# Second expert layer: a plain put per choice, stationary gate/up weights, weights reloaded for tiles of dynamic owner

## Chip, cores and metric

One NeuronCore of a Trainium2 chip runs the kernel. The metric is the device time of one execution in microseconds (us), median of the runs shown.

## The reference, cut to what matters

Four layers in a row, each added to the residual `x` (4 x 256 tokens of 256 features, f32): a state-space layer, an expert layer (8 experts, 2 chosen per token), attention, and a second expert layer. Only this last one changes:

```python
logits = x @ router_weight.T + router_bias                  # 1024 tokens, 16 experts
top_val, top_idx = jax.lax.top_k(logits, 4)
top_val = softmax(top_val)                                  # router_scores: 4 per token, else 0
gate_up = einsum('th,ehd->etd', x, gate_up_proj) + gate_up_proj_bias[:, None, :]
gate = minimum(gate_up[..., ::2], 7.0)
up = clip(gate_up[..., 1::2], -7.0, 7.0)
glu = gate * sigmoid(gate * 1.702)
out = einsum('etd,edh->eth', (up + 1.0) * glu, down_proj) + down_proj_bias[:, None, :]
out = (out * router_scores.T[:, :, None]).sum(axis=0)       # 256 features in, hidden and out
```

## The kernel before

**Slots and tiles.** The kernel computes only the four chosen experts of each token. A chosen pair (token, expert) is a slot; slots of one expert are gathered into tiles of 128. There are `ALL_TILES` = 47 tiles: tiles 0 to 15 (`EXPERT_TILES`) belong to experts 0 to 15 by construction, and tiles 16 to 46 (`MORE_TILES` = 31) to the experts that have more than 128 tokens. Their owner is found at run time, and PE reads it into a register (`value_load` of `owner_i`, L2048).

**Planning (`moe_sparse`, L1564 on).** PE turns the normed rows (L168) and makes the logits (L1991). VectorE runs a long chain of small dependent steps (L1846 to L1911): the top four, the softmax weights, each slot's rank, tile and lane. It writes one-hot matrices `at_plain` (tile) and `at_lane` (lane) for pairs of token tiles (L1918, L1920). ScalarE scales `at_plain` by the token's number into `at_tile` (L1774, one operation for the four choices of a token tile), and 32 small matmuls (L2020) put each slot's token number where it belongs. VectorE makes `slot_row` of them (L1924, L1926). Then the gathers can start. Behind the slot matmuls PE spreads the down bias by eight products with the turned scores (L2029), which VectorE adds to `x` (L1947).

**Gate and up bias.** It enters as a matmul of its own: three f16 parts of every expert's bias stand in 80 rows (`bias16`), and a one-hot column of the tile's owner picks the right ones (L2056). VectorE and ScalarE split the parts during planning (L1938 to L1944, L1777 to L1781).

**The tile loop.** In PE's iteration j: turn the hidden of tile j - 2 (L2067), bias matmul and gate/up of tile j (L2056, L2058), down of tile j - 2 (L2076), turn the gathered rows of tile j + 2 (L2041). In gate/up the turned rows `xgt` are stationary and the weights `w_gu` move, 512 columns at a time. The result has slots on the partitions, so the hidden must be turned ahead of down. VectorE clips gate (L1955) and up (L1956), multiplies with the sigmoid (L1964) and makes the hidden (L1975); ScalarE does the sigmoid (L1792), the copies of both turns (L1787, L1798) and the output times its score (L1810). GpSimd issues the indirect DMAs, in this order: scatter of tile j, gather of tile j + 6 (six buffers `xg`; it waits for tile j's output).

**Sums in DRAM.** The scatter (L1741) adds the tile's 128 output rows into one of two arrays `sums_dram` (even and odd tiles), as

```python
pool.indirect_dma_start(sums_dram[j % 2], bass.IndirectOffsetOnAxis(ap=slot_row[:, j:j + 1], axis=0),
                        y[:, j % 4, :], None, compute_op=ALU.add).then_inc(s_add[j % 2], 16)
```

It waits for the scatter two tiles earlier. Array 1 is cleared, and array 0 gets `x` (L1825), ahead of the first scatter. At the end both arrays (2 x 1 MB) are read back, the odd one by ScalarE's queue and the even one by SyncE's (L1694), VectorE adds them (L1979), and the result is stored in four pieces (L1709).

**Weights.** All 16 experts' weights (16 x 768 KB) were loaded during attention and stay in SBUF.

The first expert layer (`moe0_sparse`, L986) already puts rows per choice with a plain indirect write (L1162), with the same gather (L1156), in a loop of 23 tiles with gate/up of 352 columns (L1512), down (L1532) and both turns (L1496, L1523).

Of the kernel before, what the change touches and what calls it, by code (L numbers as in the profile page):

```python
# [18 lines left out]
P = 128  # L19
TOKENS = 1024  # L20
DIM = 256
# [892 lines left out]
PARTS = 80  # L914


class SlotConsts:


    def __init__(self, kit):  # L920
# [5 lines left out]
        self.lane_low = kit.sb("lane_less_tokens", [P, 1])  # L926
# [11 lines left out]
        self.token = kit.sb("token_marks", [P, TILES])  # L938
# [9 lines left out]
    def pool(self, pool):  # L948
# [5 lines left out]
        pool.wait_ge(self.s_iota, 6)  # L954
        pool.memset(self.ones[:], 1.0).then_inc(self.s_ones, 1)
        pool.memset(self.ones_row[:], 1.0).then_inc(self.s_ones, 1)

    def vector(self, dve):
# [7 lines left out]
        dve.tensor_scalar(self.lane_low[:], lane[:], float(-TOKENS), None, ALU.add).then_inc(done, 1)  # L966
# [9 lines left out]
        dve.wait_ge(done, 8)  # L976
        dve.tensor_scalar(self.token[:], col[:, 0:TILES], float(P), self.lane_low[:], ALU.mult,
                          ALU.add).then_inc(done, 1)
# [3 lines left out]
                          ALU.add).then_inc(done, 1)  # L982
        self.made = 15
# [580 lines left out]
def moe_sparse(nc, G, loads, C):  # L1564
# [5 lines left out]
    E, TOP = L1_EXPERTS, L1_TOP  # L1570
    x, xn, bank, ident = G["x"], G["norm"][-1], G["bank"], G["ident"]
    r_raw, r_bias, biases, down_bias, s_small = loads.r_raw, loads.r_bias, loads.biases, loads.down_bias, loads.s_small
    rows = nc.dram_tensor("moe1_rows_dram", (ROWS_KEPT, ROW), F32, kind="Internal").ap()
    sums_dram = [nc.dram_tensor(f"moe1_sums{p}_dram", (ROWS_KEPT, DIM), F32, kind="Internal").ap() for p in range(2)]
    by_tile = lambda ap: ap.rearrange("(t p) c -> p t c", p=P)
    with ExitStack() as stack:
# [15 lines left out]
        lane, lane32, col, before, ones, ones_row = C.lane, C.lane32, C.col, C.before, C.ones, C.ones_row  # L1592
        fractions, tile_keys, bars, flip, token = C.fractions, C.tile_keys, C.bars, C.flip, C.token
# [16 lines left out]
        empty = kit.sb("empty_slot_lane", [P, ALL_TILES])  # L1610
        slot_row = kit.sb("slot_row", [P, ALL_TILES], mybir.dt.int32)
# [4 lines left out]
        bias_hot = kit.sb("tile_expert_hot16", [PARTS, ALL_TILES], F16)  # L1616

        bias_cols = kit.sb("bias_columns", [P, 4, PARTS])
        bias16 = kit.sb("bias_parts", [PARTS, 512], F16)
        bias_rest = kit.sb("bias_rest", [PARTS, 512])  # L1620
        bias_mid = kit.sb("bias_middle", [PARTS, 512], F16)
        bias_low = kit.sb("bias_low", [PARTS, 512], F16)

        zeros = kit.sb("zero_rows", [P, 2 * DIM])
# [6 lines left out]
        hid_t = kit.sb("slot_hidden_turned", [P, 2, 2, P])  # L1631
# [3 lines left out]
        last = [xt[:].rearrange("p k (u d) -> p (k u) d", d=DIM), xn[:]]  # L1635
# [14 lines left out]
        s_bias = kit.sem("bias_part_done")  # L1650
        s_rest = kit.sem("bias_rest_done")
# [12 lines left out]
        s_sums_0 = kit.sem("sums_empty_written")  # L1664
        s_sums_1 = kit.sem("sums1_cleared")
        s_sums_x = kit.sem("sums0_started")
# [9 lines left out]
        s_h = kit.sem("slot_hidden_turned")  # L1676
        s_ht = kit.sem("slot_hidden_turned_saved")
# [4 lines left out]
        s_add = [kit.sem(f"slot_out_added{p}") for p in range(2)]  # L1682
        s_last = [[kit.sem(f"last_sums{p}_part{j}_loaded") for j in range(4)] for p in range(2)]
# [3 lines left out]
        def added(j):  # L1687

            return 16 * (j // 2 + 1)

        def load_sums(eng, p):
            eng.wait_ge(s_add[p], added(ALL_TILES - 2 + (ALL_TILES + p) % 2))
            for j in range(4):
                eng.dma_start(last[p][:, 2 * j:2 * j + 2, :],  # L1694
                              by_tile(sums_dram[p][2 * P * j:2 * P * j + 2 * P, :])).then_inc(s_last[p][j], 16)

        with nc.Block() as block:
            @block.sync
            def _(sp):
# [7 lines left out]
                for j in range(4):  # L1707
                    sp.wait_ge(s_final, j + 1)
                    sp.dma_start(by_tile(G["out"][2 * P * j:2 * P * j + 2 * P, :]),  # L1709
                                 x[:, 2 * j:2 * j + 2, :]).then_inc(s_stored, 16)  # L1710
# [1030 lines left out]
```

## Time and profile before

| | |
|---|---|
| median of 3 runs | 642.42 us (642.24 to 651.47) |
| profiled execution | 643.52 us, its span 641.6 us |
| granted TensorE clock, mean | 0.924 |
| TensorE / VectorE / ScalarE / GpSimd busy | 82% / 59% / 41% / 53% |
| second expert layer, from its first turn (429.55 us) to the end | 212 us |
| its tile loop, first to last gate/up | 155 us |

Busy shares are means over stages that have different limits. What follows is read by stage. Times in the rows are microseconds from the span's start.

### The profile page before, as it was taken

How to read it: one execution, taken by the hardware profiler on the slowest of the kernel's cores; microseconds unless marked ns; L12 is line 12 of the kernel's file. 1: busy time of each engine (PE TensorE's matmuls, PEld its weight loads, DVE VectorE, ACT ScalarE, POOL GpSimd, SP SyncE). 2: the span in 40 equal slices, each digit the busy share in tenths (PEclk: the TensorE clock that was granted, in tenths of full speed). 3: DMA queues.
4: the chain of work that ended last, by engine and by line, in shares of the span. 5: the costliest groups of instructions: out<-in, count | busy, mean ns of one | idle time of the engine just before them, and what ended most of it. 6: DMA issues, size and time to landing. Idle time of an engine off the chain costs nothing. (4 is left out here: it accounts for less than half of the span.)

```text
span 641.6 us, 9276 instructions
## 1 busy us (share of the span) xinstructions
PE 528.3 (82%) x2737; PEld 335.2 (52%) x2737; DVE 381.4 (59%) x976; ACT 263.3 (41%) x605; POOL 337.9 (53%) x318
## 2 busy tenths in 40 slices
PE   1998799889597989990997999666799999999990
PEld 1443344434363666670554777565556666566650
DVE  5895788877357122136586999665844455455441
ACT  2778211201131444400787888501344444344340
POOL 3000997551213667513771999640238787787761
PEclk9999899999988999995797999885599999999996
DMA  7000200000096233240003883013135555454448
GB/s 249 9 1 1 75 0 2 1 0 1 20 256 198 84 93 101 77 147 1 2 1 105 284 271 135 3 57 104 30 106 85 85 85 76 79 85 73 81 61 220
DMA packets 46152, 53.57 MB, mean 83 GB/s; under 512 B 8296, under 2 KB 37752, under 8 KB 46104
## 3 DMA queue, kind: packets, MB, share of 16 engines
q0 software_dynamic: 11232, 18.84, 15.7%
q1 hardware_dynamic: 29576, 30.89, 15.3%
q10 hardware_dynamic: 5296, 3.24, 1.7%
q8 instruction: 25, 0.41, 0.3%
q14 instruction: 23, 0.19, 0.1%
HBM read 37.90 MB, written 15.05 MB: 83 GB/s over the span
## 5 line engine op out<-in xcount | busy, mean ns | idle before, releaser
L1741 POOL DMA_INDIRECT moe_sums_dram<-shared_gate_up,slot_row x47 | 76.3, 1623 | 33.3 <-ACT shared_gate_up L1810 30.8
L2058 PE MATMUL banks<-moe_gate_up,slot_x_turned 128*128 (+1 forms) x188 | 89.4, 598 | 0.0
L1733 POOL DMA_INDIRECT slot_x<-moe_rows_dram,slot_row x47 | 46.5, 989 | 40.8 <-DVE slot_row L1926 26.8
L1955 DVE TENSOR_SCALAR slot_gate<-banks 128x256 f32<-128x256 f32 x47 | 20.0, 425 | 73.4 <-PE banks L2058 73.4
L590 PE MATMUL banks<-scaled_x,g_masked 128*128 128x512 f32 x112 | 57.8, 625 | 6.9 <-DVE banks L715 6.8
L2469 POOL TENSOR_TENSOR w_qkv_raw<-probs,shared_gate_up 128x768 f16<-128x768 f32 x32 | 52.5, 1647 | 9.8 <-ACT shared_gate_up L2486 9.4
L1792 ACT ACTIVATE slot_sigmoid<-slot_gate 128x256 f32<-128x256 f32 x47 | 19.6, 417 | 87.2 <-DVE slot_gate L1955 87.2
L715 DVE TENSOR_TENSOR banks<-banks,target_factors 128x512 f32<-128x512 f32 x60 | 41.5, 692 | 18.9 <-PE banks L590 18.6
L2076 PE MATMUL banks<-moe_down,slot_hidden_turned 128*128 (+1 forms) x188 | 48.4, 380 | 1.4 <-ACT slot_hidden_turned L1798 1.4
L2076 PEld LDWEIGHTS banks<-moe_down,slot_hidden_turned 128*128 128x128 f32 x188 | 35.5, 190 | 25.9 <-issue 23.5
L2058 PEld LDWEIGHTS banks<-moe_gate_up,slot_x_turned 128*128 128x128 f32 x188 | 35.6, 192 | 25.3 <-issue 23.2
L168 PE MATMUL banks<-identity,normed_x 128*128 128x128 f32 x64 | 14.4, 419 | 40.2 <-PEq L64 17.8
L790 POOL TENSOR_TENSOR g_masked<-pair_masks,g_scores 128x384 f32<-128x384 f32 (+1 forms) x16 | 17.9, 1134 | 52.2 <-ACT g_scores L676 52.2
L2483 ACT ACTIVATE probs<-banks 128x384 f32<-128x384 f32 x64 | 31.6, 494 | 12.8 <-PE banks L2385 11.2
L1389 DVE TENSOR_TENSOR moe_slot_hidden<-moe_slot_gate,banks 128x176 f32<-128x176 f32 x23 | 7.8, 338 | 48.7 <-ACT moe_slot_gate L1212 48.7
L590 PEld LDWEIGHTS banks<-scaled_x,g_masked 128*128 128x128 f32 x112 | 19.2, 195 | 32.7 <-DVE banks L715 26.4
L2385 PE MATMUL banks<-attention_masks 128*128 128x256 bf16 x128 | 36.2, 283 | 0.0
L2498 DVE TENSOR_REDUCE minus_peak_columns<-banks 128x2 f32<-128x256 f32 x64 | 32.4, 548 | 5.7 <-PE banks L2385 5.6
L538 POOL TENSOR_TENSOR scaled_x<-x_tok,source_factors 128x512 f32<-128x512 f32 x28 | 29.8, 1078 | 11.2 <-PE banks L590 11.2
L168 PEld LDWEIGHTS banks<-identity,normed_x 128*128 128x128 f32 x64 | 12.9, 224 | 41.3 <-issue 41.3
L1512 PE MATMUL banks<-moe_gate_up,moe_slot_x_turned 128*128 (+1 forms) x92 | 32.0, 471 | 1.2 <-ACT moe_slot_x_turned L1205 0.6
L1162 POOL DMA_INDIRECT moe_parts_dram<-moe_slot_out,moe_put_row x23 | 22.7, 985 | 19.1 <-ACT moe_slot_out L1230 17.9
(332 smaller groups left out, 1326.4 us busy)
## 6 DMA issues: line engine op xcount, KB each, us to landing
moe_gate_up<-moe_gate_up_dram SPq DMA_DIRECT2D x16, 512.0 KB, 4.0
moe_down<-moe_down_dram SPq DMA_DIRECT2D x16, 256.0 KB, 5.1
moe_gate_up<-moe_gate_up_dram SPq DMA_DIRECT2D x11, 256.0 KB
moe_rows_dram<-normed_x SPq DMA_DIRECT2D x2, 1024.0 KB, 5.0
moe_down<-moe_down_dram SPq DMA_DIRECT2D x8, 176.0 KB
w_in_raw<-w_in_dram SPq DMA_DIRECT2D x2, 672.0 KB, 6.4
moe_sums_dram<-zero_rows SPq DMA_DIRECT2D x1, 1152.0 KB
residual<-x_dram SPq DMA_DIRECT2D x4, 256.0 KB, 4.4
```

The costliest lines, as they stand in the source:

```text
L538: return eng.tensor_tensor(by_head(scaled_of(n)), by_head(x_src), bc(fs[:, k, src, :], 2, HEAD_DIM), ALU.mult)
L590: pe.matmul(acc(t), weights, scaled_of(n), start=first, stop=(k == 0), skip_group_check=True).then_inc(s_lvl, 1)
L715: dve.tensor_tensor(by_head(acc(t)), by_head(acc(t)), bc(factor, 2, HEAD_DIM), ALU.mult).then_inc(s_mul, 1)
L1512: m = pe.matmul(out, xgt[:, j % 3, k, :], w_gu[:, :, k, bass.ds(L0_FEATURES * e, L0_FEATURES)], start=k == 0, stop=k == KT - 1)
L1733: pool.indirect_dma_start(xg[:, j % 6, :], None, rows, bass.IndirectOffsetOnAxis(ap=slot_row[:, j:j + 1], axis=0)).then_inc(s_xg[j % 6], 16)
L1741: pool.indirect_dma_start(sums_dram[j % 2], bass.IndirectOffsetOnAxis(ap=slot_row[:, j:j + 1], axis=0), y[:, j % 4, :], None, compute_op=A ...
L2058: m = pe.matmul(out.rearrange("p (c f) -> p c f", f=P), xgt[:, j % 3, k, :], w_gu[:, bass.ds(4 * e, 4), k, :], start=False, stop=k == KT - 1)
L2076: m = pe.matmul(bank[6 + j % 2][:, 0:DIM], hid_t[:, j % 2, b, :], w_d[:, bass.ds(2 * e + b, 1), :].squeeze(1), start=b == 0, stop=b == 1)
L2385: return pe.matmul(out, ident_b, bc(m, 1, 2), start=False, stop=True, skip_group_check=True)
L2469: pool.tensor_tensor(probs_lo[:, n % 3], probs[:, n % 2], probs_hi[:, n % 3], ALU.subtract).then_inc(s_lo, 1)
L2483: act.activation(probs[:, n % 2, jj], banks[:, 4 + jj, 0:SPAN], ACT.Exp)
L2498: dve.tensor_reduce(peak_rows[:, n % 2, qt, :, PEAK_ROW:PEAK_ROW + 1].squeeze(2), banks[:, 2 * (n % 2):2 * (n % 2) + 2, P * qt:P * (2 * qt ...
```

## The change

Five things change, all in the second expert layer:

1. Each choice has a DRAM row of its own, `parts_dram` (4 x 1024 rows and spare ones for empty slots). The scatter is a plain write to `put_row`, no longer an addition, and no longer waits for an earlier one. Nothing is cleared or copied ahead of it. At the end the four rows of each token are read back (8 pieces of 512 KB, even ones on SyncE's queue, odd ones on ScalarE's), VectorE reduces them and adds the residual, piece by piece.
2. In gate/up the weights are stationary, in eight 128 x 128 blocks, and the 128 turned rows move. Features come out on the partitions, so the hidden is used by down as it is: the turn of the hidden and its copy go.
3. For tiles 16 to 46 SyncE reads the owner and reloads that expert's gate/up weights from DRAM (512 KB) into one of four buffers, carved out of `xn` and `xt`. Down still takes its weights from SBUF through the register.
4. The gate/up bias is now a column per tile (`bias_of`, `clip_of`), made by four small f32 products behind the slot matmuls and applied by VectorE's clipping operations, in halves of 128 columns. The bias matmul and its three f16 parts go.
5. Marks now number the choice, not the token: three of four scalings of `at_tile` are ScalarE operations of one column block each (24 for 8), the fourth is GpSimd's, and VectorE takes seven steps for two from the slot marks to the row numbers. The down-bias products stand ahead of the slot matmuls on PE, and PE's second turn waits for the residual additions.

```diff
@@ SyncE
-                sp.dma_start(sums_dram[0][TOKENS:ROWS_KEPT, :], zeros[:, 0:DIM]).then_inc(s_sums_0, 16)
-                sp.dma_start(by_tile(sums_dram[1]), bc(zeros[:, 0:DIM], 1, TILES + 1)).then_inc(s_sums_1, 16)
-                load_sums(sp, 0)
+                sp.wait_ge(s_rows_x, 16)
+                sp.wait_ge(s_owner, 2)
+                for j in range(EXPERT_TILES, ALL_TILES):
+                    o = j - EXPERT_TILES
+                    e = sp.value_load(owner_i[0:1, o:o + 1], min_val=0, max_val=E - 1)
+                    if o >= OWN:
+                        sp.wait_ge(s_gu, j - OWN + 1)
+                    sp.dma_start(w_own[j % OWN].rearrange("p (b g) k f -> p b (g k f)", b=2),
+                                 G["moe1_gate_up"][bass.ds(2 * P * e, 2 * P), :].rearrange("(b p) c -> p b c", p=P)
+                                 ).then_inc(s_own[j % OWN], 16)
+                load_parts(sp, 0)
@@ GpSimd
                 def scatter(j):
                     pool.wait_ge(s_y, j + 1)
-                    if j >= 2:
-                        pool.wait_ge(s_add[j % 2], added(j - 2))
-                    pool.indirect_dma_start(sums_dram[j % 2], ..., y[:, j % 4, :], None, compute_op=ALU.add)
+                    pool.indirect_dma_start(parts_dram, ... put_row[:, j:j + 1] ..., y[:, j % 4, :], None)
@@ load_parts, one half on each of two queues
+            for j in range(ALL_TILES - 4, ALL_TILES):
+                eng.wait_ge(s_put[j % 4], put_done(j))
+            for i in range(p, TILES, 2):
+                n = TOP * P
+                eng.dma_start(last[:, i, :, :].rearrange("p k d -> p (k d)"),
+                              parts_dram[n * i:n * i + n, :].rearrange("(p k) c -> p (k c)", k=TOP)
+                              ).then_inc(s_last[i], 16)
@@ VectorE
-                    dve.tensor_scalar(gate[:, j % 2], halves[:, :, 0, :], LIMIT, None, ALU.min).then_inc(s_gate, 1)
...
+                    for b in range(2):
+                        dve.tensor_scalar(gate[:, j % 2, b, :], blocks[:, b, 0, :], bias_of[:, b, 0, j:j + 1], LIMIT,
+                                          ALU.add, ALU.min).then_inc(s_gate, 1)
...
+                for i in range(TILES):
+                    dve.wait_ge(s_last[i], 16)
...
+                    dve.tensor_reduce(last_sum[:, i % 2, :], last[:, i, :, :].rearrange("p k d -> p d k"), AX.X,
+                                      ALU.add).then_inc(s_sum, 1)
+                    dve.wait_ge(s_sum, i + 1)
+                    dve.tensor_tensor(x[:, i, :], x[:, i, :], last_sum[:, i % 2, :], ALU.add).then_inc(s_final, 1)
@@ PE, gate_up
+                        pe.wait_ge(s_own[j % OWN], 16 * (o // OWN + 1))
...
-                    pe.matmul(out, bias_hot[:, j:j + 1].broadcast_to([PARTS, P]), bias16[:], start=True, stop=False)
-                    for k in range(KT):
-                        m = pe.matmul(out.rearrange("p (c f) -> p c f", f=P), xgt[:, j % 3, k, :],
-                                      w_gu[:, bass.ds(4 * e, 4), k, :], start=False, stop=k == KT - 1)
+                    for c in range(4):
+                        for k in range(KT):
+                            weights = w_gu[:, 4 * e + c, k, :] if j < EXPERT_TILES else w_own[j % OWN][:, c, k, :]
+                            m = pe.matmul(bank[2 + j % 2][:, P * c:P * c + P], weights, xgt[:, j % 3, k, :],
+                                          start=k == 0, stop=k == KT - 1, skip_group_check=True)
@@ PE, order
                 turn(0)
+                pe.wait_ge(s_x, 4)
                 turn(1)
-                pe.wait_ge(s_bias, 4)
                 for j in range(ALL_TILES + 2):
-                    if j >= 2:
-                        turn_hidden(j - 2)
```

## Rows read from the trace of the kernel before

**Rows 1.** Busy time of each engine in stages; the row below names columns.

```profile
core 0: us, PE busy (x) PEld busy (x) DVE busy (x) ACT busy (x) POOL busy (x), PEclk, DMA share, GB/s
428.30:440.80 12.50, 11.18 (x52) 10.72 (x52) 2.96 (x8) 1.20 (x2) 2.77 (x12) 0.50 0.60 201
440.80:457.90 17.10, 7.21 (x57) 5.15 (x57) 14.47 (x52) 5.14 (x12) 0.00 (x0) 0.50 0.04 4
466.10:621.40 155.30, 151.40 (x592) 94.70 (x593) 77.41 (x244) 66.29 (x182) 112.35 (x86) 0.99 0.50 83
621.40:641.60 20.20, 3.71 (x17) 2.47 (x15) 4.48 (x10) 2.38 (x6) 5.10 (x4) 0.68 0.73 183
```

**Rows 2.** Timeline of one tile: start, us, engine, line, operation, count [idle before].

```profile
562.77 1.88 PE L2058 MATMUL banks<-moe_gate_up,slot_x_turned 128*128 x4
564.49 1.03 PE L2076 MATMUL banks<-moe_down,slot_hidden_turned 128*128 x4
565.01 0.98 POOL L1733 DMA_INDIRECT slot_x<-moe_rows_dram,slot_row  x1 [0.31 <-issue]
565.35 0.38 PE L2041 MATMUL banks<-identity,slot_x 128*128 128x128 f32 x2
565.55 0.47 ACT L1810 ACTIVATE shared_gate_up<-banks,slot_score 128x256 f32<-128x256 f32 x1
566.01 1.88 PE L2058 MATMUL banks<-moe_gate_up,slot_x_turned 128*128 x4
566.31 1.64 POOL L1741 DMA_INDIRECT moe_sums_dram<-shared_gate_up,slot_row  x1 [0.31 <-ACT shared_gate_up L1810]
```

**Rows 3.** Timeline of PE around one f32 product of 128 columns.

```profile
65.66 0.49 PE L569 MATMUL banks<-xbc 128*128 128x128 f32 x2
65.98 0.38 PE L559 MATMUL banks<-identity,xbc 128*128 128x128 f32 x2
```

**Rows 4.** First expert layer: put (min/median/max ns), gate/up starts three tiles apart.

```profile
L1162 POOL DMA_INDIRECT moe_parts_dram<-moe_slot_out,moe_put_row x23: 969/988/1008, 215.9 to 274.7; - x23
...
240.35 1.41 PE L1512 MATMUL banks<-moe_gate_up,moe_slot_x_turned 128*128 x4
...
248.68 1.40 PE L1512 MATMUL banks<-moe_gate_up,moe_slot_x_turned 128*128 x4
```

**Rows 5.** DMA issues: queue, count, KB each, median us to landing.

```profile
slot_x<-moe_rows_dram,slot_row POOLq DMA_INDIRECT x47, 2.8
moe_sums_dram<-shared_gate_up,slot_row POOLq DMA_INDIRECT x47, 3.9
...
moe_parts_dram<-moe_slot_out,moe_put_row POOLq DMA_INDIRECT x23, 2.4
...
moe_rows_dram<-moe_weight ACTq DMA_DIRECT2D x1, 64.0 KB, 2.2
...
moe_rows_dram<-moe_weight ACTq DMA_DIRECT2D x1, 32.0 KB, 6.4
```

**Rows 6.** Stages: the first layer's loop, and the weights' load in attention.

```profile
212.00:240.00 28.00, 25.85 (x122) 18.79 (x121) 4.73 (x20) 13.41 (x40) 17.23 (x19) 1.00 0.29 86
...
360.00:380.00 20.00, 18.59 (x266) 15.68 (x264) 19.62 (x49) 16.92 (x42) 19.06 (x15) 1.00 0.87 284
```

**Rows 7.** Timeline from the saved scores to the first gather.

```profile
448.08 0.59 ACT L1769 ACTIVATE moe_scores_turned<-banks 16x512 f32<-16x512 f32 x1 [0.27 <-PE banks L2014]
...
456.75 1.11 PE L2020 MATMUL banks<-token_at_tile,slot_at_lane 128*128 128x47 f16 x8 [0.49 <-ACT token_at_tile L1774]
457.79 7.19 PE L2029 MATMUL banks<-moe_down_bias,moe_scores_turned 16*128 16x256 f32 x16
...
458.20 0.21 DVE L1926 SCALAR_TENSOR_TENSOR slot_row<-banks,empty_slot_lane 128x47 int32<-128x47 f32 x1
...
459.26 1.09 POOL L1733 DMA_INDIRECT slot_x<-moe_rows_dram,slot_row  x1 [26.79 <-DVE slot_row L1926]
```

**Rows 8.** Timeline of the end, behind the last down.

```profile
627.76 1.55 POOL L1741 DMA_INDIRECT moe_sums_dram<-shared_gate_up,slot_row  x1 [0.95 <-ACT shared_gate_up L1810]
632.19 1.91 SPq L1694 DMA_DIRECT2D moe_xt<-moe_sums_dram  x4
636.07 2.84 DVE L1979 TENSOR_TENSOR residual<-moe_xt,normed_x 128x512 f32<-128x512 f32 x4 [12.69 <-DMA moe_xt<-moe_sums_dram]
```

More of the change, by code:

```diff
@@ L954, in pool @@
         pool.wait_ge(self.s_iota, 6)
+        for h in range(2):
+            n = L1_TOP * TILES // 2
+            pool.iota(self.mark1_i[:, n * h:n * h + n], [[P * L1_TOP, TILES // 2], [1, L1_TOP]],
+                      (-L1_TOP * TOKENS // 2, 1)[h], L1_TOP).then_inc(self.s_iota, 1)
+        pool.iota(self.unused1_i[:], [[P, ALL_TILES]], L1_TOP * TOKENS // 2, 1).then_inc(self.s_iota, 1)
         pool.memset(self.ones[:], 1.0).then_inc(self.s_ones, 1)
@@ L975, in vector @@
                           ALU.add).then_inc(done, 1)
-        dve.wait_ge(done, 8)
-        dve.tensor_scalar(self.token[:], col[:, 0:TILES], float(P), self.lane_low[:], ALU.mult,
-                          ALU.add).then_inc(done, 1)
+        dve.wait_ge(done, 7)
         dve.tensor_scalar(self.mark[:], col[:, 0:L0_TOP * TILES], float(P), self.lane_next[:], ALU.mult,
@@ L982, in vector @@
                           ALU.add).then_inc(done, 1)
+        dve.wait_ge(self.s_iota, 9)
+        dve.tensor_copy(self.mark1[:], self.mark1_i[:]).then_inc(done, 1)
+        dve.tensor_copy(self.unused1[:], self.unused1_i[:]).then_inc(done, 1)
         self.made = 15
@@ L1570, in moe_sparse @@
     E, TOP = L1_EXPERTS, L1_TOP
+    OWN = 4
     x, xn, bank, ident = G["x"], G["norm"][-1], G["bank"], G["ident"]
@@ L1573, in moe_sparse @@
     rows = nc.dram_tensor("moe1_rows_dram", (ROWS_KEPT, ROW), F32, kind="Internal").ap()
-    sums_dram = [nc.dram_tensor(f"moe1_sums{p}_dram", (ROWS_KEPT, DIM), F32, kind="Internal").ap() for p in range(2)]
+    parts_dram = nc.dram_tensor("moe1_parts_dram", (TOP * TOKENS + ALL_TILES * P, DIM), F32, kind="Internal").ap()
     by_tile = lambda ap: ap.rearrange("(t p) c -> p t c", p=P)
@@ L2015, in _ @@
                     m.then_inc(s_score_t, 1)
-                for c in range(TILES * TOP):
-                    pe.wait_ge(s_plain, c // (2 * TOP) + 1)
-                    pe.wait_ge(s_hot, c // TOP + 1)
-                    m = pe.matmul(bank[7][:, 0:ALL_TILES], at_lane[:, c, :], at_tile[:, c, :], start=c == 0,
-                                  stop=c == TILES * TOP - 1)
-                m.then_inc(s_slots, 1)
                 pe.wait_ge(s_score_s, 2)
                 for i in range(TILES):
-                    b = (3, 4, 5, 6)[i // 2]
-                    if i == 4:
-                        pe.wait_ge(s_rest, 1)
+                    b = (2, 3, 4, 1)[i // 2]
                     m = pe.matmul(bank[b][:, DIM * (i % 2):DIM * (i % 2) + DIM], score_t[:, P * i:P * i + P],
@@ L2032, in _ @@
                         m.then_inc(s_spread_bias, 1)
+                for c in range(TILES * TOP):
+                    pe.wait_ge(s_plain, c // (2 * TOP) + 1)
+                    if c % TOP == TOP - 1:
+                        pe.wait_ge(s_hot_p, c // (2 * TOP) + 1)
+                    else:
+                        pe.wait_ge(s_hot, c // TOP * (TOP - 1) + c % TOP + 1)
+                    m = pe.matmul(bank[7][:, 0:ALL_TILES], at_lane[:, c, :], at_tile[:, c, :], start=c == 0,
+                                  stop=c == TILES * TOP - 1)
+                m.then_inc(s_slots, 1)
+                pe.wait_ge(s_bias, 1)
+                pe.wait_ge(s_owner, 1)
+                for c in range(4):
+                    m = pe.matmul(bank[6][:, ALL_TILES * c:ALL_TILES * c + ALL_TILES], bias_t[:, c, :], owner_t[:],
+                                  start=True, stop=True, skip_group_check=True)
+                m.then_inc(s_bias_mm, 1)
                 owners = [j if j < EXPERT_TILES else None for j in range(ALL_TILES)]
```

209 lines of the change are left out of this document (99 added, 110 removed).

## The prediction

> **What bounds the kernel now.** I read the busy time of each stage first, then the timeline of one tile of the second expert layer, then its start and its end. The change touches nothing ahead of 428 us. The reader is to see that the tile loop (gate/up, down and the transposes of 47 tiles) is 155.3 us long and TensorE is busy in 151.4 of them, at a granted clock of 0.99 [rows 1]; here TensorE's time is the path. Within one tile the starts show how it is spent [rows 2]: gate/up 562.77 to 564.49 (1.72 us), down to 565.35 (0.86), then three equal parts of 0.22 (x turned, hidden turned, bias matmul), and the next gate/up begins at 566.01: 3.24 a tile, without a hole. GpSimd is exactly as full in the same rows: accumulating scatter 1.64, gap 0.31, gather 0.98, gap 0.31, also 3.24. Either engine alone would hold the loop at this pace. 47 tiles of 3.24, less 2 x 1.08 (two first intervals have no down and no hidden turn), are 150.1 us; the other 5.2 are the slow clock at the loop's start (about 0.7) and a few late gathers (about 4.5). Ahead of the loop, VectorE's chain of small steps rules (14.5 busy of 17.1 us), and behind it DMA does (share 0.73) [rows 1].
>
> **Gate and up with stationary weights.** Removed per tile: the bias matmul (0.22), the hidden turn (0.22). Two matmuls of 512 columns become eight of 128. An f32 matmul shows as two passes, so 4 long passes become 16 short ones, with a load each. If a load hides under the pass before, columns decide, and they are the same in number: 1.72. The nearest row is an f32 product of 128 columns: its two passes start at 65.66 and the next instruction's at 65.98 [rows 3]. In 0.32 us lie the first load and two streams of about 0.107 each; had the second load not been hidden it would be 0.43. So a pass is 0.107 to 0.112, and 16 cost 1.76 (upper bound 0.32 / 2 x 16 = 2.56). TensorE's tile becomes 1.76 + 0.86 + 0.22 = 2.84, 0.40 less. GpSimd's becomes, with the first layer's plain put of 0.99 [rows 4], 0.99 + 0.31 + 0.98 + 0.31 = 2.59, under that. VectorE does nine short operations for six; its rows in the tile add up to under 2 us, and even 0.1 more for each of three leaves it below 2.84. ScalarE loses a copy. None of these two sets the end.
>
> The two passes of [rows 3] overlap a load with a stream. The Trainium skill, "TensorE: Matmul & The Clock Gate", section "The mechanism", says that a weight load overlaps matmuls in flight only where the row group differs. By that each of the 16 passes would pay load and stream, 0.21, and a tile 1.7 more; by the row it pays nothing. The trace disagrees with it here.
>
> **What is late next: the gather.** Tile j's gather buffer comes free by its output, and PE turns tile j + 6 two tiles after down(j). From down's end (565.35) ScalarE's output ends at 566.02 and the scatter starts at 566.31, 0.96 later [rows 2]; with the plain put 0.99 and a gap of 0.31 the gather is issued at +2.26 and lands 2.8 later [rows 5], at +5.06. Two tiles of 2.84 are 5.68, so 0.6 is spare where today there is 1.4. For tiles of dynamic owner the sequencer must then still read the owner register, ahead of gate/up. The first layer's loop has this same chain with the plain put, and less PE work (gate/up 352/512 x 1.72 = 1.18, down 0.86, two turns 0.44, so 2.48 a tile, 7.4 for three). It takes 8.33 for three tiles (gate/up starts 240.35 and 248.68) [rows 4]. The chain spans three tiles, and 8.33 - 1.18 - 0.86 = 6.29 of it is not gate/up or down. With the new ones it is 6.29 + 1.76 + 0.86 = 8.91: 2.97 a tile for the 31 dynamic tiles. The 16 fixed ones read no register and stay at 2.84.
>
> **The reload.** 31 more loads of 512 KB. While today's weights stream, a DMA share of 0.87 moves 284 GB/s [rows 6], so one load takes 524 KB / 284 = 1.85 us x 0.87 = 1.6 us of all 16 engines. Gather and put cost 0.29 x 2.6 = 0.75 a tile in the first layer [rows 6]. Together 2.4 of 3.0 us: it fits, and four buffers ask for each load three tiles ahead, so the load itself is hidden. Its price is what it does to the gathers between. The bounds: 0, or one whole load ahead of the gather, 1.6. The only row of a small DMA in a full stream is the first layer's write of scores: 6.4 us to land, for 2.2 of one twice its size on quiet engines [rows 5], but of far more and smaller pieces than a gather's 128 rows. I take 0.3, near the low end, as a load occupies the engines about half of the time; spread over three tiles that is 0.1, up to 0.53 at the other end. The dynamic tile is 3.07 (2.84 to 3.5).
>
> The Trainium skill, "DMA: Bandwidth & Descriptors", section "Queues, rings and completion order", says that an engine drains a whole packet, typically 9 to 17 descriptors, of one queue ahead of the next one's turn. By that a gather could stand behind a whole load's share of its engine, the upper bound above, and the sum would be about 654; no row here shows a gather beside a load.
>
> **The loop's sum.** 15 x 2.84 + 31 x 3.07 + 1.8 for the last gate/up, less 2 x 0.86 for the two first, is 137.9. Late gathers: the same ones with less spare, 6 for today's 4.5. The clock is at half ahead of the loop today (0.50 until 466 [rows 1]), and PE will have rested longer; 1.2 for 0.7. 145.1 for 155.3: 10.2 gained (17.3 if the dynamic tiles run at 2.84).
>
> **The start.** The eight down-bias products (7.19 us at the half clock, 457.79 on) move ahead of the slot matmuls [rows 7]. They start when the scores are saved, at 448.7 (448.08 + 0.59), and end near 455.8; then four groups of about 1.03 follow, to 459.9 instead of 457.86: 2.0 late. They leave the path behind, where they covered the gathers' landing; that cover is not missed, as the gathers are now later themselves. VectorE's two steps to the row numbers (the slots are done at 457.86, the second step starts at 458.20, so about 0.3 a step from PSUM and by its length of 0.21 somewhat less else) become seven: 1.1 more. First gather at 462.4 for 459.26 [rows 7]. Behind it: owners at 463.3, eight passes of the new bias product (under 2 us), three small VectorE steps, then the four residual additions (0.6 each), to 468.6; the second turn waits for them, and gate/up with it: 469.1 for 466.16. 3.0 lost (2 to 4). ScalarE's 24 small scalings instead of 8 and GpSimd's four lie beside VectorE's 1.6 us per pair of tiles; if they didn't, 0.5. The removed 2.3 MB of cleared and copied sums (share 0.60 at 428 to 441 [rows 1]) lay beside PE's work and give nothing.
>
> **The end.** After the last gate/up (621.4) today the last scatter goes at 627.76, the second half of the sums' load at 632.19, the first addition at 636.07, the end at 641.6 [rows 8]: 20.2. Without the hidden turn and its copy the last put goes about 1.9 earlier, and lands in 2.4 for 3.9: load at +7.3 for +10.8, 3.5 won. But 4 MB are read for 2 MB (half of which came early), in pieces of 4 KB, at 284 to 350 GB/s 12 to 15 us. VectorE reduces 1024 elements (1.2 by its rate of about 1 ns an element, [rows 8] show 0.7 for 512) and adds 256 (0.35), 1.6 with the step between, x 8 = 12.8 beside it. First pair landed at +4.8, four pairs of 3.2, then 2.3 for the output: 20 from load to end, for 9.4. Net 10.6 - 3.5 = 7.1 lost (5 to 9).
>
> **Sum.** -10.2 + 3.0 + 7.1 = -0.1 on the profiled span of 641.6, whose own time is 643.5; the median shown is 642.4, and I carry the difference to that. Forecast 642.
>
> **Rivals.** (a) The gathers are never late and PE's 2.84 holds for all tiles: -17.3 + 10.1 = -7, 635. For it: 0.6 spare in the sum; against it: the first layer's 8.33 for a PE work of 7.4. (b) Slower: the reload delays each dynamic gather by about 1.5, so that tiles take 3.5; 31 x 0.43 more is 13, 655. It decides from a landing of 4.3 us on (today 2.8). For it: a share of 0.8 and the 6.4 us row; against: the load is issued near gate/up's end and the gather near the put, and a late tile moves them apart. (c) Loads don't hide under 128-column streams: 46 x 1.7 = 78 more, 720; [rows 3] speak against. (d) The tail or start is off by more than its bounds, either way.
>
> **Chances.** Forecast 0.47 (its own range 637 to 650), (a) 0.25, (b) 0.2, (c) 0.03, (d) 0.05. No more than 2 in 10 left out: 631 to 660. About 2%, 13 us, is what I call a difference: faster 0.05, same 0.78, slower 0.17.
>
> **What would show it.** Starts of gate/up passes 0.11 apart; gate/up starts 2.84 apart in tiles 0 to 15 and 3.0 to 3.1 behind; the gather's landing at 2.8 to 3.2; no idle time of PE before a wait for the new loads; first gate/up at 469; 20 us from the last part's load to the end. I am wrong if gathers beside loads take over 4 us, if PE waits on a tile's weights, or if the end's reads run far from 300 GB/s.

## The result and the profile after

The changed kernel takes 656.9 us (median of 4 runs, 655.3 to 661.7) and the one before 642.6 (4 runs): ratio 1.023, 95% interval 1.019 to 1.027. The forecast was 642, so it is 15 us slower than forecast. That is inside the outer range of 631 to 660, but outside the forecast's own 637 to 650, and it is a loss clear of the noise where no change was forecast (a loss had a chance of 0.17). The profiled run took 655.3, with a span of 653.5 for 641.6 before: 11.9 to explain.

Stages first. These rows answer to [rows 1]: planning, then the loop from the first to the last start of gate/up, then the end. Columns are as there.

```profile
core 0: us, PE busy (x) PEld busy (x) DVE busy (x) ACT busy (x) POOL busy (x), PEclk, DMA share, GB/s
...
440.80:457.90 17.10, 11.85 (x67) 8.21 (x65) 15.68 (x53) 6.70 (x24) 2.06 (x4) 0.50 0.04 4
468.60:619.10 150.50, 139.00 (x1004) 125.44 (x1004) 103.45 (x376) 49.55 (x136) 83.10 (x85) 0.98 0.57 183
619.10:653.50 34.40, 4.78 (x29) 3.77 (x27) 21.79 (x32) 2.47 (x6) 3.88 (x4) 0.63 0.46 169
```

Measured between the same two instructions, the kernel before needs 153.1 for the loop and 21.9 for the end. So the loop gives back 2.6, not 10; the end costs 12.5, not 7; the first gate/up starts 2.1 later, of which 0.9 was there before the changed part began. In the loop TensorE rests for 11.5 of 150.5 us, where before it rested for some 4. Its timeline around one late tile shows why (compare [rows 2]):

```profile
571.67 2.02 PE L2092 MATMUL banks<-slot_x_turned,normed_x 128*128 128x128 f32 x16
573.53 1.03 PE L2104 MATMUL banks<-moe_down,slot_hidden 128*128 x4
574.40 0.38 PE L2073 MATMUL banks<-identity,slot_x 128*128 128x128 f32 x2
574.62 1.95 PE L2092 MATMUL banks<-slot_x_turned,normed_x 128*128 128x128 f32 x16
576.40 1.03 PE L2104 MATMUL banks<-moe_down,slot_hidden 128*128 x4
578.55 0.44 PE L2073 MATMUL banks<-identity,slot_x 128*128 128x128 f32 x2 [1.12 <-DMA slot_x<-moe_rows_dram,get_row]
579.50 1.69 PE L2092 MATMUL banks<-slot_x_turned,moe_xt 128*128 128x128 f32 x13 [0.51 <-ACT slot_x_turned L1802]
```

The tile that begins at 574.62 has its down at 576.40: 1.78 for the 16 passes, 0.111 each. The down takes 0.87 and the turn 0.22, and that is a tile of 2.87. But the turn at 578.55 came 1.28 after its turn in line (577.27): TensorE stood for the gathered rows, then for ScalarE's copy of them, and 4.88 passed between two gate/ups. This happens in about every third tile. All waits of TensorE between 515 and 620 (total us, times, longest):

```profile
PE banks L2073 <- DMA slot_x<-moe_rows_dram,get_row: 5.3, 9, 1.1
PE banks L2092 <- ACT slot_x_turned L1802: 4.9, 10, 0.6
PE banks L2092 <- DVE slot_up L1975: 0.6, 1, 0.6
```

No row names the reloaded weights. They do their harm on the DMA engines. Queues (packets, MB, share of 16 engines) and issues from 515 to 610:

```profile
q1 hardware_dynamic: 7149, 13.79, 46.1%
q0 software_dynamic: 2650, 7.44, 23.5%
...
normed_x<-moe_gate_up_dram SPq DMA_DIRECT2D x14, 512.0 KB, 3.8
moe_xt<-moe_gate_up_dram SPq DMA_DIRECT2D x13, 512.0 KB, 3.9
moe_parts_dram<-shared_gate_up,put_row POOLq DMA_INDIRECT x29, 3.2
slot_x<-moe_rows_dram,get_row POOLq DMA_INDIRECT x28, 4.6
```

The gather's median there is 4.6 us, for 2.8 in [rows 5]. (That median is of those gathers whose landing the view shows. From the completion events of all 31 gathers of the dynamic tiles, used from here on, the median is 3.9 and the largest 5.0, for 2.84 and 4.85 before.)

The end, VectorE and the reads (compare [rows 8]); two of eight pieces stand here, the others are alike:

```profile
627.95 2.03 SPq L1708 DMA_DIRECT2D moe_gate_up<-moe_parts_dram  x4
627.96 2.19 ACTq L1708 DMA_DIRECT2D moe_gate_up<-moe_parts_dram  x4
632.77 1.88 DVE L2001 TENSOR_REDUCE last_sum<-moe_gate_up 128x256 f32<-128x1024 f32 x1 [9.39 <-DMA moe_gate_up<-moe_parts_dram]
634.69 0.43 DVE L2004 TENSOR_TENSOR residual<-residual,last_sum 128x256 f32<-128x256 f32 x1
635.03 1.88 DVE L2001 TENSOR_REDUCE last_sum<-moe_gate_up 128x256 f32<-128x1024 f32 x1
...
650.47 0.42 DVE L2004 TENSOR_TENSOR residual<-residual,last_sum 128x256 f32<-128x256 f32 x1
```

A piece takes 2.26 us, eight follow each other without a hole, and from 640 to 642 the DMA share is down to 0.29 from over 1.0: the reads are done while VectorE is in its fourth piece, and it alone sets the rest.

The start (compare [rows 7]):

```profile
449.65 7.19 PE L2044 MATMUL banks<-moe_down_bias,moe_scores_turned 16*128 16x256 f32 x16 [0.68 <-ACT moe_scores_turned L1790]
456.78 2.69 PE L2055 MATMUL banks<-token_at_tile,slot_at_lane 128*128 128x47 f16 x32
461.81 1.11 POOL L1758 DMA_INDIRECT slot_x<-moe_rows_dram,get_row  x1 [3.89 <-DVE put_row L1941]
465.59 2.47 DVE L1962 TENSOR_TENSOR residual<-residual,banks 128x512 f32<-128x512 f32 x4
468.12 0.69 PE L2073 MATMUL banks<-identity,slot_x 128*128 128x128 f32 x2 [2.50 <-DVE residual L1962]
```

All four groups of slot matmuls together take 2.69 here, where I counted 4 x 1.03; the clock is 0.50 in both. They end at 459.47, 0.7 later than in the kernel before once the 0.9 from ahead is taken off.

### The profile page after: what moved, and what is told of

Same layout as the page of the kernel before. It is cut to its first block and busy times, and to the rows that moved or that the text cites. A ratio compares the mean times of both kernels' runs of the same rounds, so it can differ in the third digit from the quotient of the medians.

```text
span 653.5 us, 10292 instructions
## 1 busy us (share of the span) xinstructions
PE 520.0 (80%) x3168; PEld 368.3 (56%) x3168; DVE 424.5 (65%) x1136; ACT 247.2 (38%) x571; POOL 308.7 (47%) x320
## 3 DMA queue, kind: packets, MB, share of 16 engines
q10 hardware_dynamic: 3744, 3.24, 1.5%
## 5 line engine op out<-in xcount | busy, mean ns | idle before, releaser
L1764 POOL DMA_INDIRECT moe_parts_dram<-shared_gate_up,put_row x47 | 46.5, 988 | 58.3 <-ACT shared_gate_up L1818 57.4
L1972 DVE TENSOR_SCALAR slot_gate<-banks,tile_biases 128x128 f32<-128x128 f32 x94 | 28.6, 346 | 47.3 <-PE banks L2092 47.3
L1758 POOL DMA_INDIRECT slot_x<-moe_rows_dram,get_row x47 | 45.8, 974 | 17.9 <-issue 14.0
L2104 PE MATMUL banks<-moe_down,slot_hidden 128*128 (+1 forms) x188 | 48.3, 380 | 0.8 <-DVE slot_hidden L1995 0.8
L2092 PE MATMUL banks<-slot_x_turned,normed_x 128*128 128x128 f32 x256 | 31.9, 278 | 3.1 <-ACT slot_x_turned L1802 2.5
L2104 PEld LDWEIGHTS banks<-moe_down,slot_hidden 128*128 128x128 f32 x188 | 32.2, 191 | 3.6 <-issue 1.2
L1975 DVE TENSOR_SCALAR slot_up<-banks,tile_up_limits 128x128 f32<-128x128 f32 x94 | 33.9, 402 | 0.0
L2092 PE MATMUL banks<-slot_x_turned,moe_gate_up 128*128 128x128 f32 x256 | 33.7, 289 | 0.0
```

The costliest lines, as they stand in the source:

```text
L1758: pool.indirect_dma_start(xg[:, j % 6, :], None, rows, bass.IndirectOffsetOnAxis(ap=get_row[:, j:j + 1], axis=0)).then_inc(s_xg[j % 6], 16)
L1764: pool.indirect_dma_start(parts_dram, bass.IndirectOffsetOnAxis(ap=put_row[:, j:j + 1], axis=0), y[:, j % 4, :], None).then_inc(s_put[j % ...
L1972: dve.tensor_scalar(gate[:, j % 2, b, :], blocks[:, b, 0, :], bias_of[:, b, 0, j:j + 1], LIMIT, ALU.add, ALU.min).then_inc(s_gate, 1)
L1975: dve.tensor_scalar(up[:, j % 2, b, :], blocks[:, b, 1, :], clip_of[:, b, 0, j:j + 1], clip_of[:, b, 1, j:j + 1], ALU.min, ALU.max).then_i ...
L2092: m = pe.matmul(bank[2 + j % 2][:, P * c:P * c + P], weights, xgt[:, j % 3, k, :], start=k == 0, stop=k == KT - 1, skip_group_check=True)
L2104: m = pe.matmul(bank[6 + j % 2][:, 0:DIM], hid[:, j % 3, b, :], w_d[:, bass.ds(2 * e + b, 1), :].squeeze(1), start=b == 0, stop=b == 1)
```

## The experiments

Every kernel is the changed one with the edit shown, unless said otherwise. They ran in three batches, each with the kernel before beside it: 644.4 us (24 runs) beside no loads, 128 KB loads, eight buffers and pair additions; 642.1 (13) beside eight buffers in the kernel before, 512 KB unused, both together, and the down-bias products behind; 642.9 (7) beside gather first, 256 KB loads, GpSimd's help and seven buffers. The chips differ by 2 us, so kernels of different batches are compared by their ratios. A table of those that bear on the loop and the end comes first. "Fixed" is the time of the first 16 intervals between gate/ups, "dynamic" the mean of the next 30; "late" is the number of the 31 gathers for dynamic tiles that took over 3.4 us to land, with the median. The last three columns are of one profiled execution each; in the profiles of 256 KB, 512 KB unused, pair additions and the last two kernels one to three completion records are missing, so their counts can be off by one.

| kernel | us | ratio, interval | fixed | dynamic | late, median |
|---|---|---|---|---|---|
| changed | 656.9 | 1.023, 1.019 to 1.027 | 47.9 | 3.42 | 23, 3.9 |
| no loads | 646.3 | 1.002, 0.999 to 1.005 | 47.3 | 3.17 | 11, 2.9 |
| 128 KB loads | 647.9 | 1.005, 1.002 to 1.008 | 47.1 | 3.14 | 10, 3.2 |
| 256 KB loads | 650.6 | 1.011, 1.005 to 1.017 | 47.9 | 3.30 | 14, 3.2 |
| 512 KB loads, unused | 658.2 | 1.021, 1.013 to 1.028 | 47.4 | 3.59 | 22, 4.0 |
| gather first | 649.9 | 1.010, 1.004 to 1.016 | 46.8 | 3.30 | 27, 4.5 |
| pair additions | 651.9 | 1.013, 1.007 to 1.018 | 47.3 | 3.41 | 23, 4.1 |
| eight buffers | 638.0 | 0.990, 0.987 to 0.993 | 46.4 | 2.86 | 27, 4.4 |
| eight buffers, pairs | 630.8 | 0.985, 0.978 to 0.993 | 46.3 | 2.86 | 26, 4.5 |
| seven buffers, pairs | 631.3 | 0.981, 0.975 to 0.987 | 46.8 | 2.90 | 26, 4.4 |

**No loads.** The reloads are gone, and the dynamic tiles multiply with weights that are already there, of the wrong expert; the rest of the work is the same.

```diff
-  sp.dma_start(w_own[j % OWN]..., G["moe1_gate_up"][bass.ds(2 * P * e, 2 * P), :]...)
-  pe.wait_ge(s_own[j % OWN], 16 * (o // OWN + 1))
-  weights = w_gu[:, 4 * e + c, k, :] if j < EXPERT_TILES else w_own[j % OWN][:, c, k, :]
+  weights = w_gu[:, 4 * (j % EXPERT_TILES) + c, k, :]
```

> The kernel after the change without the 31 reloads: tiles 16 to 46 take the resident gate/up weights of expert j mod 16 (so their gate/up is of the wrong expert), and read the owner register for down as before. Theory A, the loads make the gathers land late (4.6 us against 2.8) and the late gathers stall every third tile: gathers land in 2.8 again, the dynamic tiles take 2.87 to 3.0 instead of about 3.45 in the mean, and the time falls by about 15 us to 641. Theory B, the chain of put, gather and owner register is too long even with quiet DMA engines: every third tile still stalls, the time stays within 3 us of 656.

The loop went to 142.3 us for 150.5: the loads cost 8 us. The total came 5 above the expected one, of which 2 are that chip's (its kernel before ran 2 above the first). The dynamic tiles still stall, 3.17 for 2.87. Gathers of 2.8 us are the rule, but 11 of 31 take over 3.4. TensorE's and GpSimd's rows around one of them:

```profile
564.48 1.03 PE L2094 MATMUL banks<-moe_down,slot_hidden 128*128 x4
...
569.21 0.44 PE L2065 MATMUL banks<-identity,slot_x 128*128 128x128 f32 x2 [0.60 <-DMA slot_x<-moe_rows_dram,get_row]
```

```profile
564.75 0.97 POOL L1750 DMA_INDIRECT slot_x<-moe_rows_dram,get_row  x1 [0.30 <-issue]
```

```profile
q0 software_dynamic: 144, 0.40, 30.4%
q8 instruction: 1, 0.02, 2.0%
```

The first two blocks are timelines, the last one the queues from 564.8 to 569.1. The gather issued at 564.75 landed 4.4 us later, with an instruction fetch on one of the 16 engines in its flight. Among the 26 gathers issued between 509 and 588, six took over 3.4 us, and four of them had such a fetch of 0.4 us or more in flight; of the 20 others one had. The last five gathers, issued from 590 on, all took 3.56 or more, and only two of them had one. That is a coincidence in one profile, not an experiment.

**How large a load may be.** Loads cut to 128 KB and 256 KB, and the full 512 KB, each with all waits in place and the resident weights used.

```diff
-  sp.dma_start(w_own[j % OWN].rearrange("p (b g) k f -> p b (g k f)", b=2), G[...][bass.ds(2 * P * e, 2 * P), :]...)
+  sp.dma_start(w_own[j % OWN].rearrange(...)[:, 0, 0:256], G[...][bass.ds(2 * P * e, P), 0:256])   # 128 KB
+  sp.dma_start(w_own[j % OWN].rearrange(...)[:, 0], G[...][bass.ds(2 * P * e, P), :])              # 256 KB
```

> As the kernel with resident weights (same part wrong), but 31 loads are issued at the same points with the same waits, of 128 KB in place of 512 KB. Theory A with the delay set by the bytes ahead of a gather: landing about 3.2 us, the dynamic tiles near 3.0, time about 643. A delay that comes with every load whatever its size (issue, a wait on its landing): landing and time as with the full loads, 656. Theory B: 656 as well.

> As the kernel with quarter loads, but 256 KB a load; resident weights used. Dynamic tiles took 3.17 without loads, 3.14 with 128 KB and 3.42 to 3.59 with 512 KB. Theory A (a gather stands behind the bytes of a load, on every engine): in between, 3.25, first to last gate/up 145, ratio 1.008. Rival B (below some share of the engines the load costs nothing, beyond it everything): 3.15 or 3.4.

> The changed kernel with all 31 loads of 512 KB and the same waits, but the matmuls of the dynamic tiles read the resident weights of expert j mod 16, so the result differs. Theory A (the loads cost by what they do to the gathers' landing): as the changed kernel, first to last gate/up 150, gathers land in 4.5, ratio 1.02. Rival B (TensorE reading its weights from buffers into which a DMA is writing, or the waits on them, costs): near the kernel without loads, first to last gate/up 142 to 145, ratio 1.003 to 1.01.

128 KB cost the loop nothing (141.2 us), 256 KB cost it 4.5 (146.8), and 512 KB whose data nobody reads cost no less than those that are used: 155.2 in this profile, with two intervals of 5.9 and 6.2 us, and a time within 2 us of the changed kernel's. The two profiles with 512 KB differ by 5 us in the loop, so one profile gives such a price only roughly; the ratios of the run times stand in the same order. So it is the bytes, growing with their number, and not TensorE's use of buffers that are written; a wait for the weights stands in no row of TensorE's waits. It is not the number of packets either: loads of 128 and of 256 KB both come in 144 packets (3744 for 26 loads, 3456 for 24, between 516 and 598), and differ in their size alone. In the changed kernel's own trace each gather tells the same: the three dynamic gathers that met no load at all landed in 2.7 to 2.8 us; those that had over 25 engine-microseconds of loads in their flight took 3.7 to 5.0.

**Eight gather buffers.**

```diff
-  xg = kit.sb("slot_x", [P, 6, ROW])        # and j % 6, j // 6, j - 5, j + 6 with it
+  xg = kit.sb("slot_x", [P, 8, ROW])
```

> The kernel after the change with eight gather buffers in place of six, so that each gather is issued two tiles earlier; loads as they are. Theory A, a latency that two tiles no longer hide: with four tiles of lead (11.5 us) it is hidden, all tiles take 2.87, the loop is 15 to 18 us shorter, time about 640. Rival, the DMA engines' throughput is the bound of the dynamic tiles (share 0.72): the lead changes nothing, 656.

This settles the loop. Gathers land as late as before the edit, or later (median 4.4, largest 6.6), and TensorE has no idle time at all:

```profile
466.90:599.20 132.30, 132.30 (x1004) 125.67 (x1003) 103.33 (x376) 48.39 (x136) 83.07 (x85) 0.98 0.65 208
```

43 of 46 intervals are 2.87 us. 18.2 us of the changed kernel's 150.5 were the missing lead (by the kernel without loads, some 10 of them are there without any load), and the loads are harmless once it is there, at a DMA share of 0.83 and 263 GB/s (window 516 to 598). With seven buffers one stall of 0.9 is left, so one more buffer buys nearly all that two do.

> As e5_both with seven gather buffers for eight. Theory A: one more buffer gives the gather 2.87 more, so 6.3 us to land instead of 3.4; the longest landing in the dynamic tiles with six buffers was 5.0. So as with eight, 46 intervals of 2.87, ratio 0.985. Rival B (with the loop at its full pace the loads come closer together and landings grow to over 6.3, as the 6.6 seen once with eight): some stalls stay, ratio 0.988 to 0.995.

**The same in the kernel before.** Eight buffers there:

> The kernel BEFORE with eight gather buffers for six, nothing else. Theory A: today's five late gathers (4.0 to 5.1 us for 3.24) disappear, all intervals 3.24, about 4.5 us off, ratio 0.993; then the tile's own saving in the change is 3.24 - 2.87 = 0.37 a tile, 17 in the loop, as between this kernel and the changed one with eight buffers. Rival B (the late tiles of the kernel before come from the queue of GpSimd itself, full at 3.24 as well): they stay, ratio 1.000.

639.2 for 642.1, ratio 0.995 (0.992 to 0.998). Its five late tiles vanish and the loop takes 148.1 for 153.1. So with buffers enough the change's loop is 132.3 for 148.1, 15.8 better; with six it is 2.6 better.

**The gather ahead of the put.** Same buffers, same loads, two lines swapped.

```diff
                 for j in range(ALL_TILES):
-                    scatter(j)
                     if j + 6 < ALL_TILES:
                         gather(j + 6)
+                    scatter(j)
```

> The changed kernel, six buffers and all loads, with one thing swapped: GpSimd issues tile j + 6's gather ahead of tile j's put. Theory A (the gather's own chain is late: down starts, the gather goes out 3.19 later and must land within 3.4): it goes out at 1.90, may take 4.7, and of the 23 late gathers of 31 few stay late; first to last gate/up 134 to 138 for 150.5, time 642 to 646, ratio 1.00. Rival B (it is the put, or all of GpSimd's queue, that fills the time, or the share of the DMA engines): the stalls stay, or come back as a wait of ScalarE's output for a free output buffer; 150, ratio 1.02.

A third of what I expected: the loop fell to 145.8 (134 to 138 expected), 649.9 us. The gather does not take the put's place at 1.90 behind down's start: it goes out at 2.38, for 3.19 with the put ahead, since it starts 0.75 behind the end of ScalarE's output, where the put started 0.27 behind. So it is 0.81 earlier, not 1.29, and may take 4.2; 19 of the 31 still take longer (median 4.5), and the put lands in 4.8 for 3.2 (windows 516 to 598). Why the landing itself grew I can't say from this run; a cheaper order gained less than one more buffer.

**The end: pair additions for the reduction.**

```diff
-  dve.tensor_reduce(last_sum[:, i % 2, :], last[:, i, :, :].rearrange("p k d -> p d k"), AX.X, ALU.add)
+  dve.tensor_tensor(last_sum[:, i % 2], last[:, i, 0:2, :], last[:, i, 2:4, :], ALU.add)
...
+  dve.tensor_tensor(last_sum[:, i % 2, 0, :], last_sum[:, i % 2, 0, :], last_sum[:, i % 2, 1, :], ALU.add)
```

> The kernel after the change with VectorE's last reduction of four rows (1.88 us a piece, 2.26 with its residual addition) replaced by an addition of 512 and one of 256 elements ahead of the residual's. If VectorE sets the end: 0.6 + 0.35 + 0.35 and steps, about 1.45 a piece, 8 x 0.8 = 6 us less, 650, until the loads' rate of 417 GB/s (1.3 us a piece) comes next. If the loads set the end: no change.

VectorE's groups in its last 30 us:

```profile
L2001 DVE TENSOR_TENSOR last_sum<-moe_gate_up 128x512 f32<-128x512 f32 x8 | 5.5, 684 | 9.5 <-DMA moe_gate_up<-moe_parts_dram 9.5
L2004 DVE TENSOR_TENSOR last_sum<-last_sum 128x256 f32<-128x256 f32 x8 | 3.4, 424 | 0.3
L2007 DVE TENSOR_TENSOR residual<-residual,last_sum 128x256 f32<-128x256 f32 x8 | 3.4, 424 | 0.3
```

Two additions of 0.68 and 0.42 for one reduction of 1.88: a piece takes 1.52 for 2.26, the last gate/up to the end 28.7 for 34.4, the time 5.0 less than the changed kernel's, and 6.6 less by the ratios.

**Both.** Eight buffers and pair additions.

> The changed kernel with eight gather buffers and the end's reduction as pair additions. Theory A (two separate losses: gathers that land late in the loop, VectorE's 2.26 us a piece at the end): the gains add up, 18.9 + 5.0 off the changed kernel's 656.9, so 633 on the first batch's chip, ratio to the kernel before 0.982; 46 gate/up intervals of 2.87; last gate/up to end 28.6. Rival B (the end is bound by its 4 MB of reads, and the additions only looked slow beside them): the gain of the pair additions shrinks once the loop ends sooner, 636 or more.

630.8 us, ratio 0.985, and with seven buffers 631.3, ratio 0.981: the two fastest, some 11 us under the kernel before and 25 under the changed one. The two gains add up in the span: 132.2 for the loop and 28.5 for the end.

**The end: GpSimd helps.** Eight buffers and pair additions, pieces 3 and 6 on GpSimd.

```diff
-  for i in range(TILES):                       # VectorE, all eight pieces
+  for i in (0, 1, 2, 4, 5, 7):                 # VectorE
+  for i in (3, 6):                             # GpSimd, the same three additions
```

> Eight buffers and pair additions, and of the end's eight pieces GpSimd adds two (3 and 6). Theory A (VectorE's 1.52 us a piece, eight in a row, sets the end, the reads run at over 400 GB/s and are done before): six pieces on VectorE, 3.0 less, 628 where the same without the split took 631, ratio 0.980. Rival B (both engines slow each other down in the same memory, or GpSimd's additions take over 4 us a piece): no gain, or slower.

635.2 us, where the kernel with seven buffers and pair additions, run beside it, takes 631.3; all four runs of the one lie above all four of the other. The timeline:

```profile
616.50 0.69 DVE L1709 TENSOR_TENSOR moe_gate_up<-moe_gate_up 128x512 f32<-128x512 f32 x1
616.51 1.79 POOL L1709 TENSOR_TENSOR moe_gate_up<-moe_gate_up 128x512 f32<-128x512 f32 x1 [9.38 <-DMA moe_gate_up<-moe_parts_dram]
617.22 1.37 DVE L1711 TENSOR_TENSOR moe_gate_up<-moe_gate_up 128x256 f32<-128x256 f32 x1
618.38 0.79 POOL L1711 TENSOR_TENSOR moe_gate_up<-moe_gate_up 128x256 f32<-128x256 f32 x1
618.62 0.83 DVE L1713 TENSOR_TENSOR residual<-residual,moe_gate_up 128x256 f32<-128x256 f32 x1
619.37 1.20 DVE L1709 TENSOR_TENSOR moe_gate_up<-moe_gate_up 128x512 f32<-128x512 f32 x1
620.61 0.42 DVE L1711 TENSOR_TENSOR moe_gate_up<-moe_gate_up 128x256 f32<-128x256 f32 x1
```

While GpSimd adds, VectorE's addition of 0.42 takes 0.83 to 1.37 and that of 0.68 takes 1.20 to 1.75; alone again, 0.42. VectorE's last addition ends 26.6 us behind the last start of gate/up, for 25.9 without the help: the 3.0 that I expected are paid back by the helped. The Trainium skill, "SBUF — State Buffer", section "Who interferes with whom", says that a VectorE instruction with two SBUF inputs contends with a GpSimd instruction that reads SBUF; the trace agrees.

But this leaves VectorE only 0.7 later, of the 4.3 by which the end grew (32.8 for 28.5). The rest is in GpSimd's closing DRAIN. Its rows, without help and with it (POOLq is GpSimd's instruction sequencer; ns, then the start in us):

```profile
L1712 POOLq DRAIN  x1: 8955/8955/8955, 606.1 to 606.1; - x1
L1724 POOLq DRAIN  x1: 8583/8583/8583, 623.8 to 623.8; - x1
```

It starts together with GpSimd's last instruction and takes 8.6 to 9.0 us. Without help it is over at 615.0, in the shadow of the end; with help at 632.4, 3.6 behind SyncE's (628.8), and the span ends at 632.6. No run varies this alone, so that the program waited for it is read from the order of these events.

**The start: the down-bias products behind the slot matmuls**, as in the kernel before, with eight buffers and pair additions.

```diff
-  (eight products score_t x down_bias into banks 2, 3, 4, 1)     # ahead of the slot matmuls
   (32 slot matmuls, then the tile-bias product)
+  (eight products score_t x down_bias into banks 2, 3, 4, 1)     # behind both
```

> e5_both with the eight down-bias products moved back behind the slot matmuls and the tile-bias product, as in the kernel before. My theory of the start (2.0 of the 3.0 us lost there are these products ahead of the slot matmuls): first gather 2 us sooner, but the slot matmuls run at the half clock, first gate/up 1 to 2 us sooner, total 1 to 2 less than e5_both. Rival (the products only filled a wait, as the slot matmuls behind them find the clock risen and their inputs ready): the last slot group ends within 0.5 us of e5_both's, the products now stand between the first gathers and the residual additions, and the first gate/up is the same or up to 3 later.

635.1 for 630.8, against my theory of the start. (The intervals of the two ratios overlap, 0.989 and 0.985; the traces decide.) The timeline of TensorE (the slot matmuls' last group, then the products) and the first gate/up:

```profile
457.36 1.47 PE L2050 MATMUL banks<-token_at_tile,slot_at_lane 128*128 128x47 f16 x8 [0.27 <-ACT token_at_tile L1795]
...
464.12 7.17 PE L2064 MATMUL banks<-moe_down_bias,moe_scores_turned 16*128 16x256 f32 x16
...
472.55 0.90 PE L2095 MATMUL banks<-slot_x_turned,moe_gate_up 128*128 128x128 f32 x3
```

The slots are done at 458.8, and with the products ahead of them at 458.6: they cost nothing there. Behind, they hold the first gate/up back from 467.8 to 472.5, 4.7 us and about the difference of the two times.

## Why the prediction was wrong, step by step

**What bounds the kernel: right.** 3.24 a tile; 4.5 us of late gathers (5.0 with eight buffers in the kernel before).

**Gate and up with stationary weights: right.** 16 passes at 0.111 (forecast 0.107 to 0.112), tile 2.87 (2.84), weight loads hidden: rival (c) is out. The rule that the prediction took from the Trainium skill, "TensorE: Matmul & The Clock Gate", section "The mechanism", that a load overlaps matmuls only where the row group differs, disagrees with this trace too; the same section also lets a load into the background weight buffer be pulled ahead, and with that the trace agrees. GpSimd's 2.59 and the other engines set nothing.

**The gather is late next: right in kind, its size by luck.** The spare of 0.6 (a landing of up to 3.4) holds: down's start to the gather's issue is 3.19 where I had 0.86 + 2.26. The 1.4 that I gave the kernel before is a slip: by the same rows its sum is 0.96 + 1.64 + 0.31 + 2.8 = 5.71 of 6.48, 0.8 spare, so the change took only 0.2 of lead. Without loads I had 2.97 a tile plus 6 us of late gathers, 0.19 a tile: 3.16. Measured without loads: 3.17, but made up of other parts. The 2.97, from the first layer's chain of three tiles, does not show here: without loads 19 of the 30 dynamic intervals are 2.94 or less, and with eight buffers they are 2.87. The stalls of the others cost some 9 us (30 x 0.30), not 6. One term was 3 too high, the other 3 too low.

**The reload: here the loop's forecast failed.** The step was "I take 0.3, near the low end", 0.1 a tile. Measured, the loads move the median landing from 2.9 to 3.9, and a dynamic tile from 3.17 to 3.42: 0.25 a tile, 7.8 us over 31 tiles for the 3.1 that I had counted; 512 KB unused gave 0.43. Of the loop's 7.6 over forecast, 4.5 lie here (30 x 3.42 = 102.6, against 30 x 3.07 + 6). The other 3.0 are in the first 16 intervals, 47.9 for 44.9: 0.5 from 2.87 for 2.84, 1.0 from the slow clock at the start (with eight buffers the first two intervals take 6.2 for 4.0, so 2.2 for my 1.2), and 1.5 from late gathers where I had put none (46.4 with eight buffers). The reason I gave, that a load occupies the engines only half of the time, was no reason: gathers are in flight for 2.8 of each 3 us as well, and the loads, never issued closer than 2.8 apart, land in 3.8, so nearly every gather meets one. I priced the median of a landing. The path pays for the latest of about each three, as a stall gives its length back as lead to the gathers already in flight (intervals of 4.1, 2.94, 2.87 follow each other). Rival (b) named this mechanism. Its price of 13 us was too high for the loop (loads 8), and the total came near its 655 only with the end's error.

**The start: wrong by 1.9 in the good direction.** Forecast 3.0, measured 1.1 (2.1 less the 0.9 from ahead). The failed term is "2.0 late": I took the slot matmuls' 1.03 a group from a row in which each group waits for its inputs. With most inputs ready, 32 take 2.69 at the same clock, and the slots are 0.7 late. The experiment shows that even this is not the products' doing: with them behind, the slots end no sooner (458.8 for 458.6). What remains is VectorE's longer chain to the row numbers, 0.9 for the 1.1 of the forecast; 0.5 is won back behind the first gather (6.8 us to the first gate/up, for 7.3).

**The end: wrong by 5.4.** Forecast 7.1, measured 12.5. The failed term is VectorE's reduction, "1.2 by its rate of about 1 ns an element", taken from additions of adjacent elements. This one steps over four rows for each output and takes 1.88, a piece 2.26 for 1.6, so 8 x 0.66 = 5.3. (Whether the step of 1 KB or the short groups of four make it slow, no run separates.) With additions of 1.52 a piece the same end is 28.7, 0.3 under what the forecast's own sum gives (21.9 + 7.1). The reads ran at 413 GB/s, above my 284 to 350, and were never the limit.

**The sum.** Over forecast: loop 7.6, end 5.4, ahead 0.9; under: start 1.9. That is 12.0 of the span, which is the 11.9 measured and the 0.1 forecast the other way. The median lies 1.6 above the profiled run, where in the kernel before it lay 1.1 below; that is the rest of the 15.

**Still open.** Why gathers without loads are late now and then: instruction fetches coincide with six of the 11 such landings, and I did not vary them. And why landings grow when the gather goes out ahead of the put.

## What to carry to other kernels

When the engine that sets the pace gets faster, work out how many microseconds each prefetch has left, and hold the latest landing of the trace against it, not the median; a lead that had already been short five times in the kernel before lost another 0.2 us, and with the loads it lacked one buffer. New traffic costs even where nobody waits for it: look at what shares its DMA engines, and buy lead (18 us for two buffers here) before moving the traffic. Price an operation only by a row of the same kind and access pattern, and a group of matmuls only by a row in which it waits for nothing. Before an idle engine is given work at the end, look at what it still has to do behind it.

## What the runs showed of the hardware that I had not expected

- VectorE reduces 4 values 256 elements apart into each of 256 outputs (1024 f32 read) in 1.88 us; two additions that do the same take 1.11.
- VectorE's f32 additions with both inputs in SBUF take 1.8 to 3.3 times as long while GpSimd adds in SBUF.
- GpSimd's closing DRAIN takes 8.5 to 9.0 us from its last instruction on, and with GpSimd at work late it is over 0.2 us ahead of the span's end (632.4 of 632.6).
- Loads of 128 KB every 3 us cost the gathers' loop nothing, 256 KB 4.5 us, 512 KB 8 to 13, by one profile each and with six buffers.
- Reads in rows of 4 KB on two queues run at 413 GB/s, all 16 engines busy:

```profile
630.00:638.00 8.00, 0.00 (x0) 0.00 (x0) 5.16 (x5) 0.00 (x0) 0.00 (x0) 0.50 1.02 413
```
